# Decoder layer on one core: value products of the second attention issued in pairs of local and side

## The chip, the cores and the metric

The kernel runs on one core of a Trainium2 chip. The time is device microseconds of one execution on that core, taken as the median of several runs. Engines are named TensorE (PE in the profile; PEld is its weight load), VectorE (DVE), ScalarE (ACT), GpSimd (POOL) and SyncE (SP).

## What is computed

One decoder layer with norms behind each part, on 4 sequences of 512 tokens of width 256, in float32:

```
x = layernorm(x + attention(x))                 # causal, one head of 256
x = layernorm(x + block_sparse_attention(x, ctx, ctx))
x = layernorm(x + mixture_of_experts(x))        # 8 experts, 2 per token, and a shared one
```

The second attention is the one that matters here. It has 16 heads of 16 columns. The 512 tokens are 4 blocks of 128. Its output is a sum of two softmax results: one of each query block with its own key block, one of each query block with its own, the left and the right block (a window of three):

```
loc_p   = softmax(Qb @ Kb^T * 0.25);            out  = loc_p @ Vb
cross_p = softmax(Qb @ Kwindow^T * 0.25);       out += cross_p @ Vwindow
```

## The kernel before, in words

The program is written engine by engine: each engine has its own instruction stream, in order, and streams meet only at semaphores (`wait_ge` and `then_inc`). There is no planner; the order in the code is the order of issue.

For each of the 4 sequences the second attention is done in two halves of 8 heads. The heads of a half make two stages. The first stage, `a`, computes scores only to find maxima: for each of 16 units (4 head pairs by 4 query blocks) two first scores, matmuls of 256 or 384 columns (L1826), into PSUM banks 0 and 1 or 2 and 3 in turn; VectorE reduces them to maxima (L1214). The second stage, `c`, which belongs to an earlier half, computes the probabilities again in transposed form: for each of 16 units a local score of 256 columns (L1848) into PSUM bank 4 and a side score of 256 or 512 columns (L1854) into bank 5. A unit is a head pair and a key block `i`; blocks 0 and 3 have one neighbour (256 columns), blocks 1 and 2 have two (512). ScalarE takes the exponential of the local score (L802) and then that of the side score (L805), both into the SBUF tile `pT`. Two units, an even and an odd one, make a pair `m` with the four heads of one value product: `pv_local(m)` issues four matmuls of 32 rows of output (L1786, eight records in the trace) into bank 6, `pv_sides(m)` another four (L1800) into bank 7, 128 or 256 columns wide.

The function `half` of TensorE runs stage `a` of one half beside stage `c` of another: in each unit `u` it issues the first scores of `u`, then the local and the side score of `u`, then one value product: behind even units the local one of pair `u // 2 - 1`, behind odd units the side one of the same pair. The last pair comes behind the loop. The first call has a stage `a` alone, then seven calls have both, and the last has a stage `c` alone. When both stages run, a local or side score of unit `u` waits for the exponential of unit `u - 1` from the same bank; when stage `c` runs alone, the banks alternate and it waits for that of unit `u - 2`.

```
old = u - 1 if a is not None else u - 2
waits = old >= 0 or (a is not None and full)
if waits:
    pe.wait_ge(s["b_exp"], 2 * (UNITS * c + old) + 1)
```

Around it: `pv_done` counts the pairs of value products. ScalarE's exponentials of pair `m` wait for pair `m - 2`; ScalarE copies bank 6 to `oT` (behind the exponentials of unit 9, and at the end), VectorE copies bank 7 (L1190, behind the maximum of unit 9, and at the end). Value products of pairs 0 and 4 wait for the copies of what stood in their bank (`oc_out` for the local ones, `os_out` for the side ones). In some halves VectorE also computes norms or pieces of a shift (L1195, L1199) between the maxima. Behind a half come projections, the first attention, and at the end of the program the shared expert and the routed experts, which the change does not touch.

Of the kernel before, what the change touches and what calls it, by code (L numbers as in the profile page):

```python
# [29 lines left out]
P = 128  # L30
B, S, D = 4, 512, 256
T = B * S
NT = S // P
# [4 lines left out]
HALF = HEADS // 2  # L38
PT_BANK = (4, 5, 6, 7)
QK_BANK = (6, 4, 7, 5)  # L40
UNITS = 16
# [28 lines left out]
PAIRS = HALF // 2  # L70
KEY_DMAS = 3
LATE_DMAS = 2 * 3
# [3 lines left out]
def side_blocks(i):  # L76
    return [n for n in (i - 1, i + 1) if 0 <= n < NT]


def build(nc, x_d, xT_d, cT_d, w_d, brow_d, bcol_d, gate_w_d, gate_b_d,  # L80
          w1_d, b1T_d, w2_d, b2_d, ws1_d, bs1T_d, ws2_d, bs2_d, out_d):
    ctx = ExitStack()
    with ctx:
        def sb(name, shape, dt=F, stack=ctx):
            return stack.enter_context(nc.sbuf_tensor(name, shape, dt))

        def sem(name):
            return ctx.enter_context(nc.semaphore(name))
# [35 lines left out]
        q_stack = sb("q_stack", [P, HEADS, S], FR, att)  # L124
        W_s.append(sb("w2_s", [P, 4, 2, KD, D], FR, att))
        k_stack = sb("k_stack", [P, HEADS // 2, S], FR, att)
# [115 lines left out]
        ps = ctx.enter_context(nc.psum_tensor("ps", [P, 8, 512], F))  # L242
# [15 lines left out]
        s = {n: sem("s_" + n) for n in names}  # L258
# [5 lines left out]
        stacked = [sem(f"s_stacked{h}") for h in range(2)]  # L264
        stacked_late = sem("s_stacked_late")
# [1306 lines left out]
        def _(pe):  # L1572
            def keep_clock(n, w=None, bank=5):

                w = W_s[1][:, 0, 0, :, :].rearrange("p k n -> p (k n)") if w is None else w
                for _ in range(n):
                    nc.tensor.matmul(ps[:, bank, :], w[:, 0:P], w, start=True, stop=True)  # L1577
# [27 lines left out]
            def project1_piece(at):  # L1605

                for m in (at, at + 1):
                    j, k, (x, y) = m // 6, m % 6 // 3, PARTS[m % 3]
                    last = nc.tensor.matmul(ps[:, 4 + j, :], W_s[0][:, 0, x, k, j * P:(j + 1) * P], a_s[:, y, k, :],
                                            start=m % 6 == 0, stop=m % 6 == 5)  # L1610
                if m % 6 == 5:
                    last.then_inc(s["qk1_ps"], 1)
# [166 lines left out]
            def half(b, a, c, ha, hc, full, v2=None, done=None, flip=0, ahead=None):  # L1779
                def pv_local(m):  # L1780
                    g, i = m // NT, m % NT
                    pe.wait_ge(s["b_exp"], 2 * (UNITS * c + 2 * m + 2) - 1)
                    if i == 0 and (full or g):
                        pe.wait_ge(s["oc_out"], 2 * c + g)
                    for j in range(4):
                        nc.tensor.matmul(ps[32 * j:32 * j + 32, 6, i * P:(i + 1) * P],  # L1786
                                         v_aug[:, i, hc * HALF + 4 * g + j, :],
                                         pT[:, m % 2, j // 2, (j % 2) * P:(j % 2 + 1) * P],
                                         start=True, stop=True, skip_group_check=True)

                def pv_sides(m):
                    g, i = m // NT, m % NT
                    sides = side_blocks(i)
                    pe.wait_ge(s["b_exp"], 2 * (UNITS * c + 2 * m + 2))
                    if i == 0 and (full or g):
                        pe.wait_ge(s["os_out"], 2 * c + g)
                    w = len(sides) * P
                    for j in range(4):
                        out = ps[32 * j:32 * j + 32, 7, :].rearrange("p (n q) -> p n q", q=P)[:, sides[0]:sides[-1] + 1:2, :]
                        last = nc.tensor.matmul(  # L1800
                            out, v_aug[:, i, hc * HALF + 4 * g + j, :],
                            pT[:, m % 2, j // 2, 2 * P + (j % 2) * w:2 * P + (j % 2 + 1) * w].rearrange("p (n q) -> p n q", q=P),
                            start=i == 0, stop=True, skip_group_check=True)
                    last.then_inc(s["pv_done"], 1)

                if c is not None:
                    pe.wait_ge(s["masks"], 4)
                    pe.wait_ge(s["aug_in"], 16 * (c + 1))
                for u in range(UNITS):
                    if a is not None:  # L1810
                        p, n = u // NT, u % NT
                        k0, nb = max(n - 1, 0), 3 if 0 < n < NT - 1 else 2
                        if u == 0:
                            pe.wait_ge(stacked[ha], 16 * (KEY_DMAS + (LATE_DMAS if ha else 0)) * (b + 1))
                        if ha and u == UNITS // 2:
                            pe.wait_ge(stacked_late, 16 * LATE_DMAS * (b + 1))
                        if not ha and u < 2:
                            pe.wait_ge(s["sel_act"], 2 * b + u + 1)
                            pe.wait_ge(s["sel_dve"], 2 * b + u + 1)
                        if done is not None and u < 2:  # L1820
                            if u or flip:
                                pe.wait_ge(s["ln_res"], done - 1 + u)
                        if u >= 2:
                            pe.wait_ge(s["a_red"], UNITS * a + u - 1)
                        for j in range(2):
                            m = nc.tensor.matmul(ps[:, 2 * ((u + flip) % 2) + j, 0:nb * P],  # L1826
                                                 q_stack[0:96, ha * HALF + PAIRS * j + p, n * P:(n + 1) * P],
                                                 k_stack[0:96, ha * (HALF // 2) + p, k0 * P:(k0 + nb) * P],
                                                 start=True, stop=True)
                        m.then_inc(s["a_ps"], 1)  # L1830
                        if ahead is not None and u < UNITS - 6:
                            keep_clock(1)
                        elif ahead is not None:
                            if u == UNITS - 6:
                                pe.wait_ge(s["xa_split"], 2 * ahead + 2)
                            project1_piece(2 * (u - UNITS + 6))
                    if c is not None:
                        g, i, p = u // 8, (u // 2) % NT, hc * (HALF // 2) + 2 * (u // 8) + u % 2
                        bank = 2 if a is None and u % 2 else 4

                        old = u - 1 if a is not None else u - 2
                        waits = old >= 0 or (a is not None and full)
                        if waits:
                            pe.wait_ge(s["b_exp"], 2 * (UNITS * c + old) + 1)
                        sides = side_blocks(i)
                        at = hc * HALF + p % PAIRS
                        qv = q_stack[:, at:at + PAIRS + 1:PAIRS, :]
                        nc.tensor.matmul(ps[:, bank, 256:512].rearrange("p (h q) -> p h q", h=2),  # L1848
                                         k_stack[0:100, p, i * P:(i + 1) * P], qv[0:100, :, i * P:(i + 1) * P],
                                         start=True, stop=True).then_inc(s["b_ps"], 1)  # L1850
                        if waits:
                            pe.wait_ge(s["b_exp"], 2 * (UNITS * c + old) + 2)
                        w = 2 * len(sides) * P
                        nc.tensor.matmul(ps[:, bank + 1, 0:w].rearrange("p (h n q) -> p h n q", h=2, q=P),  # L1854
                                         k_stack[0:98, p, i * P:(i + 1) * P],
                                         qv[0:98, :, :].rearrange("p h (n q) -> p h n q", q=P)[:, :, sides[0]:sides[-1] + 1:2, :],
                                         start=True, stop=True).then_inc(s["b_ps"], 1)
                        if u == 2 and v2 is not None:
                            pe.wait_ge(s["v2_out"], v2)
                        if u >= 2:  # L1860
                            (pv_local, pv_sides)[u % 2](u // 2 - 1)
                if c is not None:
                    pv_local(UNITS // 2 - 1)
                    pv_sides(UNITS // 2 - 1)
# [260 lines left out]
```

## Time and profile before

| | us |
|---|---|
| median of 3 runs | 779.57 |
| lowest and highest | 776.71, 779.90 |
| profiled execution, first to last instruction | 785.6 |
| TensorE busy in it | 725.9 (92%) |
| VectorE busy | 518.3 (66%) |
| ScalarE busy | 411.1 (52%) |
| GpSimd busy | 257.9 (33%) |

The profiled execution is one execution with the hardware profiler on; its time stands only as its span, and it lies above the median of the timed runs. Busy shares are averages over stages with different limits. Ends of matmuls are modelled, so what a matmul costs is read from one start to the next.

### The profile page before, as it was taken

The page shows a single profiled execution, that of the slowest core. Times are in us where ns is not written, and L with a number is a line of the kernel's source. Part 1 is how long each engine was busy: PE and PEld are TensorE (multiplying, and loading weights), DVE is VectorE, ACT ScalarE, POOL GpSimd, SP SyncE. Part 2 cuts the span into 40 slices and gives each one's busy share as a digit, 9 for nine tenths or more (in the row PEclk, how much of TensorE's full clock was granted, in tenths as well). Part 3 has the DMA queues.
Part 4 walks back from the last instruction along what each step waited for, and adds up shares of the span by engine and source line. Part 5 has one row for each costly group of instructions (what it writes and reads, how often), then busy time and mean ns, then how long its engine had stood idle before and what let it go on. Part 6 is the DMA issues. An engine that isn't in the chain of part 4 may idle for free.

```text
span 785.6 us, 15903 instructions
## 1 busy us (share of the span) xinstructions
PE 725.9 (92%) x4982; PEld 598.1 (76%) x4983; DVE 518.3 (66%) x946; ACT 411.1 (52%) x966; POOL 257.9 (33%) x231
## 2 busy tenths in 40 slices
PE   7688999999999999999999499999999999999981
PEld 5666766877686757659998398888888888888870
DVE  3758788788878776666874257566666665665672
ACT  1231556556645663564241144666766766666652
POOL 5663212052215101200247522333333333333262
PEclk9989999999999999999999599999999999999995
DMA  9742332404040524005500217881221221221261
GB/s 293 11 147 50 63 88 66 86 28 125 26 83 27 148 84 85 6 10 207 182 28 15 17 34 255 269 242 34 40 36 31 40 39 28 40 40 27 35 200 41
DMA packets 53386, 64.89 MB, mean 83 GB/s; under 512 B 16096, under 2 KB 42464, under 8 KB 52448
## 3 DMA queue, kind: packets, MB, share of 16 engines
q1 hardware_dynamic: 44896, 53.82, 25.6%
q0 software_dynamic: 8448, 10.53, 7.9%
q8 instruction: 25, 0.41, 0.2%
q14 instruction: 17, 0.14, 0.1%
HBM read 46.16 MB, written 18.03 MB: 82 GB/s over the span
## 4 chain that ended last, share of the span: by engine, by line
PE 80%; DVE 8%; issue 5%; DMA 2%; POOL 2%; ACT 2%; POOLq 0%; DVEq 0%; SPq 0%; ACTq 0%
PE ps L273 35%; PE ps L2037 15%; PE ps L1826 6%; PE ps L2022 4%; PE ps L1800 3%; PE ps L1854 3%; PE ps L1786 3%; PE ps L1848 2%; PE ps L1875 2%; PE ps L1582 1%; DMA row_sum<-yw,tab_f 1%; PE ps L1997 1%; PE ps L1577 1%; PE ps L1769 1%; DVE mx L1214 1%
## 5 line engine op out<-in xcount | busy, mean ns | idle before, releaser
L2037 PE MATMUL ps<-we,hT 128*128 x624 | 141.2, 379 | 0.1
L2037 PEld LDWEIGHTS ps<-we,hT 128*128 128x128 f32 x624 | 115.6, 190 | 14.7 <-issue 0.5
L1214 DVE TENSOR_REDUCE mx<-ps 128x4 f32<-128x512 f32 (+1 forms) x128 | 103.4, 818 | 20.4 <-PE ps L1826 19.1
L639 POOL DMA_INDIRECT row_sum<-yw,tab_f x36 | 57.1, 1587 | 157.2 <-issue 133.4
L908 ACT ACTIVATE hT<-ps,b1T 128x128 f32<-128x128 f32 x312 | 84.9, 384 | 42.0 <-PE ps L2022 42.0
L1455 DVE COPY hp<-ps 128x512 f32<-128x512 f32 x78 | 53.7, 691 | 56.5 <-PE ps L273 56.5
L802 ACT ACTIVATE pT<-ps 128x256 f32<-128x256 f32 x128 | 49.2, 385 | 68.9 <-PE ps L1848 59.4
L1826 PE MATMUL ps<-k_stack,q_stack 96*128 96x256 f32 (+1 forms) x256 | 69.4, 352 | 2.7 <-DVE res L1082 1.5
L273 PE MATMUL ps<-xT_s,ws_s 128*128 128x256 f32 x384 | 54.3, 293 | 12.0 <-issue 11.7
L972 DVE TENSOR_TENSOR home_even<-we,home_even 128x1024 fp32r<-128x1024 f32 x40 | 47.2, 1221 | 23.5 <-ACT home_even L689 23.5
L805 ACT ACTIVATE pT<-ps 128x256 f32<-128x256 f32 (+1 forms) x128 | 62.3, 487 | 0.1
L1826 PEld LDWEIGHTS ps<-k_stack,q_stack 96*128 96x128 f32 x256 | 38.7, 188 | 29.7 <-issue 19.3
L273 PEld LDWEIGHTS ps<-xT_s,ws_s 128*128 128x128 f32 x384 | 49.9, 197 | 14.9 <-issue 14.9
L972 DVE TENSOR_TENSOR home_odd<-we,home_odd 128x1024 fp32r<-128x1024 f32 x38 | 44.8, 1221 | 24.5 <-ACT home_odd L689 24.5
L273 PE MATMUL ps<-home_even,xT 128*128 128x512 f32 x240 | 59.9, 398 | 0.0
L273 PE MATMUL ps<-home_odd,xT 128*128 128x512 f32 x228 | 57.8, 402 | 0.0
L851 ACT ACTIVATE h_full<-ps,b1T 128x256 f32<-128x256 f32 x64 | 26.1, 475 | 59.1 <-PE ps L273 31.3
L273 PEld LDWEIGHTS ps<-home_even,xT 128*128 128x128 f32 x240 | 43.6, 188 | 8.4
L689 ACT ACTIVATE home_even<-we 128x1024 fp32r x40 | 40.1, 1049 | 18.7 <-PE ps L273 9.2
L273 PE MATMUL ps<-ws_s,h_s 128*128 128x256 f32 x384 | 49.3, 289 | 0.4 <-DVE h_s L972 0.3
L273 PEld LDWEIGHTS ps<-ws_s,h_s 128*128 128x128 f32 x384 | 48.2, 198 | 0.9 <-issue 0.5
L611 POOL DMA_INDIRECT xs<-x_rows,tab_f x39 | 40.3, 1033 | 25.3 <-PE ps L1997 13.5
(264 smaller groups left out, 1354.5 us busy)
## 6 DMA issues: line engine op xcount, KB each, us to landing
we<-in_w SPq DMA_DIRECT2D x16, 1024.0 KB
k_stack<-k_rows SPq DMA_DIRECT2D x24, 256.0 KB, 4.9
k_rows<-k_s SPq DMA_DIRECT2D x16, 256.0 KB, 2.1
q_stack<-q_rows SPq DMA_DIRECT2D x48, 64.0 KB, 5.4
x_raw<-in_xT SPq DMA_DIRECT2D x4, 512.0 KB, 4.7
XW<-in_x SPq DMA_DIRECT2D x4, 512.0 KB, 8.7
c_raw<-in_cT SPq DMA_DIRECT2D x4, 512.0 KB, 5.1
q_rows<-q_s SPq DMA_DIRECT2D x8, 256.0 KB, 2.7
```

Source lines behind the costliest of these rows:

```text
L273: m = nc.tensor.matmul(out, lhs(a), rhs(b), start=first and n == 0, stop=last and n == 2, skip_group_check=check)
L611: pool.indirect_dma_start(out=xs[:, q, :], out_offset=None, in_=x_rows, in_offset=bass.IndirectOffsetOnAxis(ap=rows_of_tile[:, t:t + 1], a ...
L639: pool.indirect_dma_start(out=row_sum, out_offset=bass.IndirectOffsetOnAxis(ap=rows_of_tile[:, t:t + 1], axis=0), in_=yw[:, q, :], in_offs ...
L689: nc.scalar.activation(out, in_, ACT.Copy).then_inc(s[name], 1)
L802: nc.scalar.activation(pT[:, m % 2, u % 2, 0:2 * P], ps[:, bank, 256:512], ACT.Exp, scale=SCALE2)\
L805: nc.scalar.activation(pT[:, m % 2, u % 2, 2 * P:2 * P + w], ps[:, bank + 1, 0:w], ACT.Exp, scale=SCALE2).then_inc(s["b_exp"], 1)
L908: last = nc.scalar.activation(hT[:, c, :], ps[:, 4 + c // 4, (c % 4) * P:(c % 4 + 1) * P], ACT.Gelu, bias=b1T[:, bass.ds(e * NH + c, 1)])
L972: nc.vector.tensor_tensor(out, full, hi.bitcast(F), ALU.subtract).then_inc(s[name], 1)
L1214: nc.vector.tensor_reduce(mx[:, i, 2 * p:2 * p + 2, r0:r0 + nb], ps[:, 2 * ((u + flip) % 2):2 * ((u + flip) % 2) + 2, 0:nb * P].rearrange( ...
L1455: nc.vector.tensor_copy(hp[:, c * 512:(c + 1) * 512], ps[:, 2 + c, :]).then_inc(s["h_out"], 1)
L1826: m = nc.tensor.matmul(ps[:, 2 * ((u + flip) % 2) + j, 0:nb * P], q_stack[0:96, ha * HALF + PAIRS * j + p, n * P:(n + 1) * P], k_stack[0:9 ...
L2037: m = nc.tensor.matmul(ps[:, 6, 0:D], hT[:, c, :], w[:, bass.ds(e, 1), KD * HID + c * D:KD * HID + (c + 1) * D].rearrange("p o n -> p (o n)"),
```

## The change

The bodies of the loop's two parts become the functions `first_scores(u)` and `probabilities(u)`, word for word. What differs is the order behind them: the local and the side value product of a pair are both issued behind the even unit, and none behind an odd unit.

```diff
                 for u in range(UNITS):
                     if a is not None:
-                        p, n = u // NT, u % NT
...
+                        first_scores(u)
                     if c is not None:
-                        g, i, p = u // 8, (u // 2) % NT, hc * (HALF // 2) + 2 * (u // 8) + u % 2
...
-                        if u >= 2:
-                            (pv_local, pv_sides)[u % 2](u // 2 - 1)
+                        probabilities(u)
+                        if u and u % 2 == 0:
+                            pv_local(u // 2 - 1)
+                            pv_sides(u // 2 - 1)
                 if c is not None:
                     pv_local(UNITS // 2 - 1)
                     pv_sides(UNITS // 2 - 1)
```

Both functions, `pv_local` and `pv_sides`, keep their waits and matmuls. No other engine's code is changed.

## Rows read from the trace of the kernel before

**Rows 1.** The page: its span, and the shares of the chain that ended last.
```profile
span 785.6 us, 15903 instructions
...
PE 80%; DVE 8%; issue 5%; DMA 2%; POOL 2%; ACT 2%; POOLq 0%; DVEq 0%; SPq 0%; ACTq 0%
```

**Rows 2.** Windows: stretch and length, busy by engine, clock, DMA share, GB/s; first half.
```profile
85.70:105.50 19.80, 19.30 (x194) 12.16 (x192) 17.14 (x34) 12.89 (x33) 5.29 (x3) 1.00 0.01 1
```

**Rows 3.** Timeline of TensorE, units 1 and 2: start, us, line, out<-in, shape, count.
```profile
87.32 0.28 PE L1848 MATMUL ps<-q_stack,k_stack 100*128 100x256 f32 x1
87.44 0.29 PE L1854 MATMUL ps<-q_stack,k_stack 98*128 98x256 f32 x1
87.56 0.52 PE L1826 MATMUL ps<-k_stack,q_stack 96*128 96x384 f32 x2
88.08 0.38 PE L1848 MATMUL ps<-q_stack,k_stack 100*128 100x256 f32 x1
88.35 0.49 PE L1854 MATMUL ps<-q_stack,k_stack 98*128 98x512 f32 x1
88.78 0.43 PE L1786 MATMUL ps<-pT,v_aug 128*32 128x128 f32 x8
```

**Rows 4.** Timeline of ScalarE, the exponentials of unit 1; idle before in brackets.
```profile
87.64 0.38 ACT L802 ACTIVATE pT<-ps 128x256 f32<-128x256 f32 x1 [0.69 <-PE ps L1848]
87.92 0.38 ACT L805 ACTIVATE pT<-ps 128x256 f32<-128x256 f32 x1
```

**Rows 5.** Timeline of ScalarE, last half, the wide exponential of unit 3.
```profile
339.23 0.59 ACT L805 ACTIVATE pT<-ps 128x512 f32<-128x512 f32 x1
```

**Rows 6.** Timeline of TensorE, units 3, 9, 10 and 13 to the end.
```profile
89.48 0.28 PE L1848 MATMUL ps<-q_stack,k_stack 100*128 100x256 f32 x1
...
96.85 0.29 PE L1848 MATMUL ps<-q_stack,k_stack 100*128 100x256 f32 x1
...
98.47 0.43 PE L1786 MATMUL ps<-pT,v_aug 128*32 128x128 f32 x8
...
102.13 0.64 PE L1800 MATMUL ps<-pT,v_aug 128*32 128x256 f32 x8
102.70 0.62 PE L1826 MATMUL ps<-k_stack,q_stack 96*128 96x384 f32 x2
103.16 0.29 PE L1848 MATMUL ps<-q_stack,k_stack 100*128 100x256 f32 x1
103.28 0.28 PE L1854 MATMUL ps<-q_stack,k_stack 98*128 98x256 f32 x1
103.49 0.43 PE L1786 MATMUL ps<-pT,v_aug 128*32 128x128 f32 x8
103.85 0.50 PE L1826 MATMUL ps<-k_stack,q_stack 96*128 96x256 f32 x2
104.19 0.28 PE L1848 MATMUL ps<-q_stack,k_stack 100*128 100x256 f32 x1
...
105.22 0.43 PE L1800 MATMUL ps<-pT,v_aug 128*32 128x128 f32 x8
```

**Rows 7.** Chain that ended last, the last local product of the first half.
```profile
105.16 0.22 PE ps L1786 x8
```

**Rows 8.** Timelines of ScalarE and VectorE: the output copies behind unit 9.
```profile
97.72 0.60 ACT L689 ACTIVATE oT<-ps 128x512 f32<-128x512 f32 x1
...
97.92 0.68 DVE L1190 COPY oT<-ps 128x512 f32<-128x512 f32 x1
```

**Rows 9.** Timeline of TensorE, fourth of the seven halves, first scores of unit 6.
```profile
204.75 0.62 PE L1826 MATMUL ps<-k_stack,q_stack 96*128 96x384 f32 x2 [0.41 <-DVE mx L1214]
```

**Rows 10.** Timeline of TensorE, last half, the scores of unit 3.
```profile
338.52 0.39 PE L1848 MATMUL ps<-q_stack,k_stack 100*128 100x256 f32 x1
338.75 0.39 PE L1854 MATMUL ps<-q_stack,k_stack 98*128 98x512 f32 x1
```

**Rows 11.** Windows, columns as in the second group: a stretch with a stage `a` alone.
```profile
60.00:65.00 5.00, 4.06 (x17) 2.54 (x17) 4.87 (x6) 0.00 (x0) 4.89 (x3) 1.00 0.00 0
```

More of the change, by code:

```diff
@@ L1804, in pv_sides, with first_scores @@
                     last.then_inc(s["pv_done"], 1)
+                def first_scores(u):
+                    p, n = u // NT, u % NT
+                    k0, nb = max(n - 1, 0), 3 if 0 < n < NT - 1 else 2
+                    if u == 0:
+                        pe.wait_ge(stacked[ha], 16 * (KEY_DMAS + (LATE_DMAS if ha else 0)) * (b + 1))
+                    if ha and u == UNITS // 2:
+                        pe.wait_ge(stacked_late, 16 * LATE_DMAS * (b + 1))
+                    if not ha and u < 2:
+                        pe.wait_ge(s["sel_act"], 2 * b + u + 1)
+                        pe.wait_ge(s["sel_dve"], 2 * b + u + 1)
+                    if done is not None and u < 2:
+                        if u or flip:
+                            pe.wait_ge(s["ln_res"], done - 1 + u)
+                    if u >= 2:
+                        pe.wait_ge(s["a_red"], UNITS * a + u - 1)
+                    for j in range(2):
+                        m = nc.tensor.matmul(ps[:, 2 * ((u + flip) % 2) + j, 0:nb * P],
+                                             q_stack[0:96, ha * HALF + PAIRS * j + p, n * P:(n + 1) * P],
+                                             k_stack[0:96, ha * (HALF // 2) + p, k0 * P:(k0 + nb) * P],
+                                             start=True, stop=True)
+                    m.then_inc(s["a_ps"], 1)
+                    if ahead is not None and u < UNITS - 6:
+                        keep_clock(1)
+                    elif ahead is not None:
+                        if u == UNITS - 6:
+                            pe.wait_ge(s["xa_split"], 2 * ahead + 2)
+                        project1_piece(2 * (u - UNITS + 6))
@@ new lines, in probabilities @@
+                def probabilities(u):
+                    g, i, p = u // 8, (u // 2) % NT, hc * (HALF // 2) + 2 * (u // 8) + u % 2
+                    bank = 2 if a is None and u % 2 else 4
+                    old = u - 1 if a is not None else u - 2
+                    waits = old >= 0 or (a is not None and full)
+                    if waits:
+                        pe.wait_ge(s["b_exp"], 2 * (UNITS * c + old) + 1)
+                    sides = side_blocks(i)
+                    at = hc * HALF + p % PAIRS
+                    qv = q_stack[:, at:at + PAIRS + 1:PAIRS, :]
+                    nc.tensor.matmul(ps[:, bank, 256:512].rearrange("p (h q) -> p h q", h=2),
+                                     k_stack[0:100, p, i * P:(i + 1) * P], qv[0:100, :, i * P:(i + 1) * P],
+                                     start=True, stop=True).then_inc(s["b_ps"], 1)
+                    if waits:
+                        pe.wait_ge(s["b_exp"], 2 * (UNITS * c + old) + 2)
+                    w = 2 * len(sides) * P
+                    nc.tensor.matmul(ps[:, bank + 1, 0:w].rearrange("p (h n q) -> p h n q", h=2, q=P),
+                                     k_stack[0:98, p, i * P:(i + 1) * P],
+                                     qv[0:98, :, :].rearrange("p h (n q) -> p h n q", q=P)[:, :, sides[0]:sides[-1] + 1:2, :],
+                                     start=True, stop=True).then_inc(s["b_ps"], 1)
+                    if u == 2 and v2 is not None:
+                        pe.wait_ge(s["v2_out"], v2)
@@ L1810, in half @@
                     if a is not None:
-                        p, n = u // NT, u % NT
[L1812 to L1819, printed above, removed]
@@ L1820, in half @@
-                        if done is not None and u < 2:
-                            if u or flip:
-                                pe.wait_ge(s["ln_res"], done - 1 + u)
-                        if u >= 2:
[L1824 to L1836, printed above, removed]
-                    if c is not None:
-                        g, i, p = u // 8, (u // 2) % NT, hc * (HALF // 2) + 2 * (u // 8) + u % 2
[L1839 to L1860, printed above, removed]
-                            (pv_local, pv_sides)[u % 2](u // 2 - 1)
```

## The prediction

> **What bounds the kernel now.** I read the page first: its span line and the shares of the chain that ended last [rows 1]. TensorE holds 80% of that chain, so a change in its order must be judged by what TensorE does next, not by busy shares. Then the windows: the change touches the second attention's halves that turn probabilities into products. There are eight. Seven run 16 units of first scores beside them, the last has none. The first of the seven takes 19.80 us with TensorE busy for 19.30 us at a granted clock of 1.00 [rows 2]. So TensorE sets the pace, and an idle tenth of a microsecond in a unit is lost.
>
> Last I read that half in order of time, matmul by matmul, as starts: an end is modelled, while the distance to the next start is what a group costs. L is the local score (L1848), S the side score (L1854), FS the first scores (L1826), PL and PS the local and side value products (L1786, L1800).
>
> The rows to look at closest are the units 1 and 2 of the half, because no value product stands between them: the order that the change makes elsewhere. L(1) starts at 87.32, L(2) at 88.08, S(2) at 88.35, that is 1.03 us after L(1) [rows 3]. TensorE's own work up to there is 0.72 us or less (L and S 0.12 each, FS 0.36, L 0.12; the last two from the rows further down). The rest is ScalarE: its exp for L(1) starts 0.32 us after L(1), its exp for S(1) 0.60 us after and lasts 0.38 us [rows 4]; 0.60 + 0.38 = 0.98, and S(2) follows 0.05 us behind. L and S have one PSUM bank each in these halves, so S of a unit can't start before the exp of the last unit's S is done. With 512 columns that exp takes 0.59 us [rows 5], which makes 0.60 + 0.59 + 0.05 = 1.24 us. So an odd unit followed straight by an even one costs at least **1.03 us from L to S, or 1.24 us where S is 512 wide** (units 2 to 5 and 10 to 13). In other pairs now, a value product stands in that gap and covers ScalarE.
>
> **The change, part by part.** The two new functions only hold the old instructions; first scores and probabilities keep their order and waits. PL stays where it is. The moved step is PS: its four products (eight records), its waits on the exp and on `os_out`, and the `pv_done` increment. It goes from behind unit 2m+3 to behind PL of unit 2m+2, for m from 0 to 6; the last pair stands together already. No DMA moves. Earlier `pv_done` buys nothing: exps that wait for it come two pairs later, and the two output copies on ScalarE and VectorE stand behind the work of unit 9 and the end in their own order.
>
> *What leaving PS out of odd units gives.* TensorE then goes S, FS, L, S. It would need 0.12 + 0.24 + 0.36 + 0.12 = 0.84 us at most from L(odd) to S(even) (S256 to FS is 0.12 [rows 3]; FS384 0.46 behind a product [rows 6], less about 0.1 of refilling). The bounds of 1.03 and 1.24 end later, so S(even) waits.
>
> *What adding PS to even units costs.* PL is 0.22 us when PS follows [rows 7], then PS to FS is 0.36 us for 128 columns (as PL to FS, 103.49 to 103.85) or 0.57 for 256 columns (102.13 to 102.70), then FS to L 0.34 for 256 and 0.46 for 384 columns [rows 6]. S to PL is 0.43 us behind a wait with 512 columns [rows 3], and 0.21 + 0.10 = 0.31 with 256 (103.28 to 103.49, and 0.10 for the restart behind a wait, an estimate: the wide 0.43 less 0.32, which is the narrow 0.21 and 0.11 for 256 columns more).
>
> New time from L(odd) to L(next odd):
> 3 to 5: 1.24 + 0.43 + 0.22 + 0.57 + 0.46 = 2.92
> 5 to 7: 1.24 + 0.31 + 0.22 + 0.57 + 0.34 = 2.68
> 7 to 9: 1.03 + 0.31 + 0.22 + 0.36 + 0.46 = 2.38
> 9 to 11: 2.60, below
> 11 to 13: as 3 to 5, 2.92
> 13 to 15: as 5 to 7, 2.68
>
> *Units 9 to 11* meet two more waits. ScalarE copies `oT` behind the exps of unit 9 and PL(4) waits for it: it stands at 98.47 = L(9) + 1.62, 0.15 behind the copy's end, and stays there. PS(4) waits for VectorE's copy of the sides, which now has slack because PS(4) comes a unit later; its end is 97.92 + 0.68 = 98.60 = L(9) + 1.75 [rows 8]. With the same 0.15, PS(4) comes at L(9) + 1.90, and L(11) at 1.90 + 0.36 + 0.34 = 2.60. While TensorE stands there, FS(11) stands behind PS(4), and VectorE's maximum of unit 11 behind that.
>
> The sum from L(3) to L(15) is 2.92 + 2.68 + 2.38 + 2.60 + 2.92 + 2.68 = 16.18 us; now it is 104.19 - 89.48 = 14.71 us [rows 6]. That is +1.47. Ahead of unit 3 PS(0) adds 0.22 with nothing taken away. At the end nothing is won: PS(7) starts at 105.22, 1.03 us behind L(15), already ScalarE's bound. Together **+1.69 us for a half**.
>
> *All halves.* Five of the seven look like this one. In the other two VectorE also has pieces of the shift and runs late: the first scores of unit 6 wait 0.41 us for it [rows 9]. That wait is paid already, so I take 1.69 - 0.41 = 1.28 us there. 5 x 1.69 + 2 x 1.28 = 11.0 us.
>
> *The last half* has two sets of banks, so L and S wait for exps two units back. Here TensorE could save: 48 removed group borders in all, six in this half. But PS(1) needs the exp of S(3), which ends at 339.23 + 0.59 = 339.82, 1.30 us behind L(3) at 338.52 [rows 5, 10], while TensorE would be there after 0.23 + 0.23 + 0.12 + 0.32 + 0.22 = 1.12 us (a wide S counted at 0.11 above a narrow one). Bounds: -2.0 (six borders at 0.34, below) and +1.7 (like the others). It stands nearer the second in wide pairs, and in narrow ones gains; I take +0.5.
>
> Sum: 11.0 + 0.5 = **11.5 us**. Against the profiled span of 785.6 us it is 797.1 us, a ratio of 1.0146; on the median of 779.57 us, which lies 6 us below that span, it gives **791.0 us**. Bounds on the likeliest: without the refilling tenth in six S of eight halves, 4.8 us less; with the two late halves not spared and the last at +1.7, 2 us more, and about 2 us if copies and exps come still later. So +6.5 to +15.5: 786 to 795 us.
>
> **Rivals.**
>
> *Faster: fewer switches between products of 32 columns and full ones decide.* The rows do show a price for each border. S256 to PL is 0.21 against 0.12 to FS, PL to FS 0.36 against 0.22 to PS [rows 3, 6, 7], and the first L behind a product 0.23 against 0.12 [rows 3, 10]: 0.09 + 0.14 + 0.11 = 0.34 us. Each half goes from 14 groups to 8, so 6 x 8 x 0.34 = 16.3 us would come back, 769.3 us of span, or 763.4 on the median. The point at which this decides: S(even) would have to be free at 0.84 us or less behind L(odd). Units 1 and 2 show 1.03 even at the narrow width, and wide ones are later. Break-even needs waits of no more than 0.34 us a pair; mine are 0.3 to 0.5, and 0.1 of refilling behind each. Chance 0.08. The Trainium skill states this as a rule (TensorEngine Tiling (Array Packing), Key Properties): changing the tiling mode drains TensorE. By it alone the merge would be the 16 us gain; the trace agrees that borders cost, and shows the wait that eats it.
>
> *No change: the two cancel.* If S(even) waited only for half of the difference because the exps of an odd unit come earlier than in units 1 and 2 (there ScalarE had stood idle for 0.69 us ahead of them [rows 4], so it was not late), the 1.7 us of a half would fall to about 0.2, 1 to 2 us in all: 780 to 782 us. The 0.32 us from L to exp would have to shrink, which no row shows. Chance 0.06.
>
> *Much slower: the clock falls.* With waits of 0.3 to 0.5 us in each pair TensorE is some 15% less dense. At half of 2.4 GHz the 19.3 us of one half [rows 2] would near 38 us, so one half alone would bring +19 us, some 810 us. Against it: from 60 to 65 us TensorE was busy for 4.06 of 5 us and the clock stayed at 1.00 [rows 11]. Chance 0.04.
>
> **How the numbers follow.** Forecast 0.82, faster 0.08, no change 0.06, clock 0.04. The predicted time is the forecast's. The 80% range widens its own 786 to 795 by 2 to 3 us on either side, since the three times before differ by 3.2 us: 783 to 798 us; it leaves out the drain rival and the clock rival, and most of the no-change one. Half a percent is 3.9 us, about the least that runs of this kernel can tell from no change. Slower by over 0.5%: 0.82 + 0.04 = 0.86; within: 0.06; faster: 0.08.
>
> **What the profile after would show.** If right: S of units 4, 6, 8, 10, 12, 14 starts 1.03 or 1.24 us behind the L ahead of it, TensorE's idle time there ends with ScalarE's L802 and L805; FS straight behind an odd S without the border; PL to PS 0.22; PS(4) waiting for VectorE's copy; L(3) to L(15) near 16.2 us. Wrong would be L(3) to L(15) under 14.7, S(even) within 0.9 us of L(odd), a clock under 1.00 in these halves, or time that moves outside them: stages behind a half should keep their lengths.

## The result, and the profile after

The changed kernel takes 789.12 us (median of 4 runs, 788.1 to 790.39) against 778.14 us for the kernel before (4 runs, 776.52 to 779.9). The ratio is 1.0144, 95% interval 1.0124 to 1.0164. It is slower, by 11.0 us; 1.0146 and 11.5 us were forecast.

The page of the changed kernel, its span and the shares of its chain:

```profile
span 787.0 us, 15903 instructions
...
PE 67%; DVE 11%; issue 7%; DMA 5%; ACT 5%; POOL 4%; DVEq 0%; POOLq 0%; SPq 0%; ACTq 0%
```

Against [rows 1] the span has grown by only 1.4 us, far less than the runs. The reason lies behind the halves: from the last value product to the end the profiled execution of before took 434.6 us and that of the changed kernel 424.5 us, 10 us less, and the first experiment below shows that these 10 us belonged to that one execution. So the halves are compared with each other, not the spans. ScalarE's share of the chain has gone from 2% to 5%, which is the first sign of where the time went.

TensorE in the first half, units 3 to 5; L is now L1845, S L1851, FS L1822, PL and PS still L1786 and L1800 (start, us, line, tiles, shape, count):

```profile
89.69 0.28 PE L1845 MATMUL ps<-q_stack,k_stack 100*128 100x256 f32 x1
89.81 0.40 PE L1851 MATMUL ps<-q_stack,k_stack 98*128 98x512 f32 x1
90.04 0.40 PE L1822 MATMUL ps<-k_stack,q_stack 96*128 96x256 f32 x2
90.44 0.38 PE L1845 MATMUL ps<-q_stack,k_stack 100*128 100x256 f32 x1
90.93 0.50 PE L1851 MATMUL ps<-q_stack,k_stack 98*128 98x512 f32 x1
91.36 0.43 PE L1786 MATMUL ps<-pT,v_aug 128*32 128x128 f32 x8
91.60 0.61 PE L1800 MATMUL ps<-pT,v_aug 128*32 128x256 f32 x8
92.15 0.62 PE L1822 MATMUL ps<-k_stack,q_stack 96*128 96x384 f32 x2
92.60 0.29 PE L1845 MATMUL ps<-q_stack,k_stack 100*128 100x256 f32 x1
```

S(4) starts at 90.93, 1.24 us behind L(3) at 89.69, the bound that units 1 and 2 had shown [rows 3]. What it waits for is the exponential of S(3), on ScalarE:

```profile
90.28 0.59 ACT L805 ACTIVATE pT<-ps 128x512 f32<-128x512 f32 x1
90.86 0.38 ACT L802 ACTIVATE pT<-ps 128x256 f32<-128x256 f32 x1
```

It ends at 90.87 and S(4) follows 0.06 us behind. All waits of TensorE's queue on ScalarE and VectorE from 85 to 365 us (us in total, times, longest), first of the changed kernel, then the row of before that answers to the first of them (85 to 352 us):

```profile
PEld ps L1845 <- ACT pT L802: 14.0, 53, 0.4
PEld ps L1786 <- ACT pT L802: 9.4, 28, 0.6
...
PEld ps L1822 <- DVE mx L1214: 8.7, 24, 0.6
PEld ps L1851 <- ACT pT L805: 7.9, 26, 0.3
```

```profile
PEld ps L1848 <- ACT pT L802: 5.8, 20, 0.4
```

L waits on ScalarE 53 times instead of 20, and the side score, which never had such a wait on record before, waits 26 times.

Units 9 to 11, TensorE first, then the two copies on ScalarE and VectorE that answer to [rows 8]:

```profile
97.67 0.29 PE L1845 MATMUL ps<-q_stack,k_stack 100*128 100x256 f32 x1
...
99.29 0.43 PE L1786 MATMUL ps<-pT,v_aug 128*32 128x128 f32 x8
99.57 0.43 PE L1800 MATMUL ps<-pT,v_aug 128*32 128x128 f32 x8
...
100.27 0.28 PE L1845 MATMUL ps<-q_stack,k_stack 100*128 100x256 f32 x1
```

```profile
98.54 0.60 ACT L689 ACTIVATE oT<-ps 128x512 f32<-128x512 f32 x1
```

```profile
98.74 0.68 DVE L1190 COPY oT<-ps 128x512 f32<-128x512 f32 x1
```

PL(4) stands at L(9) + 1.62 and PS(4) at L(9) + 1.90, behind the end of VectorE's copy at 99.42.

The windows, columns as in [rows 2]: the first half, and the last.

```profile
85.70:107.20 21.50, 20.01 (x194) 12.73 (x192) 17.05 (x34) 13.11 (x33) 4.32 (x3) 1.00 0.00 1
...
347.50:362.70 15.20, 13.59 (x165) 7.66 (x163) 10.21 (x9) 11.89 (x33) 0.00 (x0) 1.00 0.01 3
```

The clock stayed at 1.00. From its first L to its last value product each half has this length, read from the starts in the timeline (first profile of before; the halves that share VectorE with shift pieces are the second and the fourth):

| half | 1 | 2 | 3 | 4 | 5 | 6 | 7 | last | sum |
|---|---|---|---|---|---|---|---|---|---|
| before | 19.25 | 19.32 | 19.35 | 19.58 | 19.35 | 18.89 | 19.05 | 14.34 | |
| after | 20.93 | 20.91 | 20.94 | 20.94 | 20.95 | 20.58 | 20.75 | 14.71 | |
| more | 1.68 | 1.59 | 1.59 | 1.36 | 1.60 | 1.69 | 1.70 | 0.37 | 11.58 |

What stands between the halves takes 115.9 us in all before and 115.8 us after, so no time has moved there.

And the steps from one odd unit's L to the next, in the first half:

| step | 1 to 3 | 3 to 5 | 5 to 7 | 7 to 9 | 9 to 11 | 11 to 13 | 13 to 15 |
|---|---|---|---|---|---|---|---|
| before | 2.16 | 2.49 | 2.50 | 2.38 | 2.32 | 2.51 | 2.51 |
| forecast | 2.38 | 2.92 | 2.68 | 2.38 | 2.60 | 2.92 | 2.68 |
| after | 2.37 | 2.91 | 2.70 | 2.37 | 2.60 | 2.91 | 2.69 |

### The profile page after: what moved, and what is told of

Read it like the earlier page. It is cut to its first block, busy times and chain, and to the rows that moved or that the text cites. A ratio compares the mean times of both kernels' runs of the same rounds, so it can differ in the third digit from the quotient of the medians.

```text
span 787.0 us, 15903 instructions
## 1 busy us (share of the span) xinstructions
PE 723.2 (92%) x4982; PEld 598.3 (76%) x4983; DVE 517.1 (66%) x946; ACT 412.4 (52%) x966; POOL 256.1 (33%) x231
## 4 chain that ended last, share of the span: by engine, by line
PE 67%; DVE 11%; issue 7%; DMA 5%; ACT 5%; POOL 4%; DVEq 0%; POOLq 0%; SPq 0%; ACTq 0%
PE ps L273 27%; PE ps L2044 15%; PE ps L2029 4%; PE ps L1822 4%; PE ps L1800 3%; POOL slot_rows L606 3%; PE ps L1851 2%; PE ps L1786 2%; ACT pT L805 2%; PE ps L1845 2%; PE ps L1882 2%; DMA slot_rows<-XW,slot_tab 2%; ACT pT L802 1%; PE ps L1582 1%; DMA row_sum<-yw,tab_f 1%
## 5 line engine op out<-in xcount | busy, mean ns | idle before, releaser
L1822 PE MATMUL ps<-k_stack,q_stack 96*128 96x256 f32 (+1 forms) x256 | 65.4, 337 | 2.9 <-DVE res L1082 1.5
L273 PE MATMUL ps<-home_even,xT 128*128 128x512 f32 x240 | 59.9, 398 | 0.0
L1822 PEld LDWEIGHTS ps<-k_stack,q_stack 96*128 96x128 f32 x256 | 41.0, 189 | 24.7 <-DVE mx L1214 11.9
L273 PE MATMUL ps<-home_odd,xT 128*128 128x512 f32 x228 | 57.8, 402 | 0.0
L1851 PE MATMUL ps<-q_stack,k_stack 98*128 98x256 f32 (+1 forms) x128 | 48.2, 379 | 2.7
L273 PEld LDWEIGHTS ps<-home_even,xT 128*128 128x128 f32 x240 | 43.6, 188 | 8.4
L273 PE MATMUL ps<-ws_s,h_s 128*128 128x256 f32 x384 | 48.9, 288 | 0.0
L273 PE MATMUL ps<-xT_s,ws_s 128*128 128x256 f32 x384 | 48.2, 285 | 0.0
L273 PEld LDWEIGHTS ps<-ws_s,h_s 128*128 128x128 f32 x384 | 48.1, 197 | 0.0
L689 ACT ACTIVATE home_odd<-we 128x1024 fp32r x38 | 38.1, 1049 | 18.7 <-issue 10.4
L273 PEld LDWEIGHTS ps<-home_odd,xT 128*128 128x128 f32 x228 | 41.4, 188 | 8.5
```

The lines of the kernel that those rows point to most:

```text
L273: m = nc.tensor.matmul(out, lhs(a), rhs(b), start=first and n == 0, stop=last and n == 2, skip_group_check=check)
L689: nc.scalar.activation(out, in_, ACT.Copy).then_inc(s[name], 1)
```

## The experiments

The theory: a merged pair of value products wins some 0.34 us of borders, and loses more, because the side score of the following even unit must wait for ScalarE's exponential of the odd unit. The main rival: the merged order costs by itself (side products behind local ones, another place of the products), and ScalarE has no part in it.

**e0_before_again.** The kernel before without an edit.

> The kernel before, unchanged, for a second profile. In the first one TensorE stood idle for 11.7 us with no releaser shown in the shared expert's matmuls (line 273, xT_s and ws_s). If that is a matter of the one execution, the stretch shows none of it here and the span comes to about 776 us, 11 us below the changed kernel's 787.0; the halves keep their lengths (L(3) to L(15) of the first near 14.7 us). If it belongs to the kernel, it stands again and the span is near 785.

Measured: 778.75 us, with a span of 776.6 us. Waits of TensorE's queue in the shared expert, 360 to 480 us, first profile of before and then this one:

```profile
PEld ps L273 <- issue: 15.4, 20, 1.9
```

```profile
PEld ps L1997 <- issue: 7.1, 1, 7.1
```

The 15.4 us without a releaser are gone, so they belonged to that one execution. They are gaps of 0.2 to 1.5 us between the matmuls of L273, from 428 us on; the granted clock was 0.50 there from 432.5 to 453.0 us, and in this second profile only from 455.7 to 462.5 us. What made the gaps stays open. In their place TensorE waits 7.1 us for gathered rows ahead of the routed experts, as the changed kernel does (7.1 us too). The first half's steps are those of before to 0.02 us. Between these two profiles the span grows by 787.0 - 776.6 = 10.4 us. The eight halves grow by 10.5 us (150.2 to 160.7 us), and what stands between and behind them by 0.0 and 0.4 us. With 11.58 us against the first profile, the 11.0 us of the runs lie between.

**e1_short_before and e2_short_after.** Both orders with ScalarE's work cut from unit 6 on. They leave out part of the softmax: only the first 64 columns of each exponential are computed, the rest of `pT` holds older values.

```diff
+                        few = P // 2 if m >= 3 else 2 * P
-                        nc.scalar.activation(pT[:, m % 2, u % 2, 0:2 * P], ps[:, bank, 256:512], ACT.Exp, scale=SCALE2)\
+                        nc.scalar.activation(pT[:, m % 2, u % 2, 0:few], ps[:, bank, 256:256 + few], ACT.Exp, scale=SCALE2)\
                             .then_inc(s["b_exp"], 1)
                         act.wait_ge(s["b_ps"], at + 2)
-                        nc.scalar.activation(pT[:, m % 2, u % 2, 2 * P:2 * P + w], ps[:, bank + 1, 0:w], ACT.Exp,
+                        few = P // 2 if m >= 3 else w
+                        nc.scalar.activation(pT[:, m % 2, u % 2, 2 * P:2 * P + few], ps[:, bank + 1, 0:few], ACT.Exp,
```

> Order of before. From unit 6 of each half on, the exponentials are taken of 64 columns instead of 256 or 512, and the rest of pT keeps old values: ScalarE's work is cut, TensorE's is the same. Both theories: TensorE is the bound in this order, so the steps from L(7) on keep their 2.38, 2.32, 2.51 and 2.51 us in the halves without late VectorE, and the time is that of before within 3 us.

> Changed order, exponentials cut as in the run above from unit 6 on. Theory (the loss is the side score waiting for the exponential of the odd unit): from unit 7 on the wait is gone and the merged products give back their borders, so the steps 7 to 9, 11 to 13 and 13 to 15 fall from 2.38, 2.92 and 2.68 to about 2.04, 2.17 and 2.17 us, below the order of before with the same cut; 9 to 11 stays near 2.60 because of VectorE's copy, and the steps of units 1 to 7 stay at 2.92 and 2.70. Total close to before, within 3 us. Rival (the side products behind the local ones are the cost themselves, and ScalarE has nothing to do with it): the steps stay at 2.9 and 2.7 us and the total stays 10 us or more above before.

Measured: the order of before 776.73 us, 0.9986 (0.9968 to 1.0003); the changed order 780.25 us, 1.0025 (1.0002 to 1.0048). Steps in the first half:

| step | 3 to 5 | 5 to 7 | 7 to 9 | 9 to 11 | 11 to 13 | 13 to 15 |
|---|---|---|---|---|---|---|
| e1, order of before | 2.49 | 2.50 | 2.38 | 2.30 | 2.39 | 2.50 |
| e2, changed order | 2.92 | 2.69 | 2.06 | 2.60 | 2.49 | 2.28 |

With whole exponentials (units 3 to 7) the changed order is slower in both columns. With short ones it falls under the order of before in 7 to 9 and 13 to 15, by 0.32 and 0.22 us. No instruction of TensorE differs between e2 and the change, so the loss there was ScalarE's. In whole runs the cut takes the changed order from 1.0144 to 1.0025, and the order of before only to 0.9986. One step of e1 missed its expectation: 11 to 13 fell from 2.51 to 2.39 us, so ScalarE holds up the order of before there by 0.12 us too. TensorE in e2, sixth half, units 13 to 15:

```profile
292.45 0.29 PE L1847 MATMUL ps<-q_stack,k_stack 100*128 100x256 f32 x1
292.57 0.39 PE L1853 MATMUL ps<-q_stack,k_stack 98*128 98x512 f32 x1
292.80 0.51 PE L1824 MATMUL ps<-k_stack,q_stack 96*128 96x384 f32 x2
293.15 0.28 PE L1847 MATMUL ps<-q_stack,k_stack 100*128 100x256 f32 x1
293.28 0.39 PE L1853 MATMUL ps<-q_stack,k_stack 98*128 98x256 f32 x1
...
294.72 0.29 PE L1847 MATMUL ps<-q_stack,k_stack 100*128 100x256 f32 x1
```

S(14) comes 0.83 us behind L(13), TensorE's own pace (0.84 in the prediction).

The 0.32 us of step 7 to 9 is not the price of a border. The two orders put side products of different widths into one odd step: from 7 to 9 the order of before has the wide PS(2) (256 columns) and the changed one the narrow PS(3) (128 columns), from 11 to 13 they have the narrow PS(4) and the wide PS(5). By the prediction's terms that is 0.21 us (0.57 less 0.36). A step from one even unit to the next holds the same instructions in both orders. L(8) to L(10) takes 2.29 us in e1 and 2.07 in e2, 0.22 us less, although S(8) in e2 stands 0.23 us behind L(8) where e1 has 0.12. So the price of the borders of one product, with nothing to hide it, is about 0.22 + 0.11 = 0.33 us, an estimate. The Trainium skill has the rule that the prediction held against the forecast (TensorEngine Tiling (Array Packing), Key Properties): a change of tiling mode drains TensorE. The 0.33 us agree with a price for each change: the gain exists, and the wait outweighs it.

The expectation missed on 11 to 13: 2.17 was expected, 2.49 came. 0.21 us of it is the wide PS(5), which it did not count. For the rest, even a 64-column exponential leaves S(12) at 0.83 us behind L(11) where TensorE's own pace would be 0.72. From L(12) to L(14), with the same instructions, e2 takes 2.62 us and e1 2.73, so the merge wins there. That 7 to 9 came as expected (2.06 for 2.04) is luck: the narrower product was not counted, and S(8) still waits (0.82 us behind L(7) where TensorE's own pace would be 0.60).

**e3_behind_odd.** Both products behind the odd unit.

```diff
-                        if u and u % 2 == 0:
+                        if u > 1 and u % 2:
                             pv_local(u // 2 - 1)
                             pv_sides(u // 2 - 1)
```

> Both products of a pair stand together behind the odd unit instead of the even one. Theory: the uncovered gap is now from an even to an odd unit of the same width, and the wait is 1.03 us (narrow) or 1.24 us (wide) from L(even) to S(odd). Steps from L(even) to the next L(even): 2 to 4 2.59, 4 to 6 2.92, 6 to 8 2.47, 8 to 10 2.38, 10 to 12 2.59, 12 to 14 2.92 us, 15.87 against 15.08 before; with the end, +1.0 us a half, and the last half some 0.5 to 1 us shorter since its side products find their exponentials done. Total +5 to +7 us against before, about half of the change's loss. Rival (merging the two products costs by itself, wherever they stand): the same +11 us as the change.

Measured: 1.0087 (1.0055 to 1.0120), a loss of 6.8 us, some of it the clock's (below). The steps from L(even) in the sixth half are 2.82, 2.92, 2.47, 2.38, 2.59, 2.92 us: five of six as worked out, and 2 to 4 longer by 0.23, because S(2) itself waits for the exponential of S(1), so that S(3) comes 1.47 us behind L(2) and not 1.24. The last half fell from 14.34 to 12.57 us. So the loss depends on where the merged products stand and on the widths of the uncovered units, which the rival can't give.

This kernel's executions spread from 781.8 to 800.7 us, and the longer ones have a lower mean clock: 0.941 to 0.959 in the four longest. The ratio leaves out three of these, but not the one of 791.95 us. The four shortest, 781.8 to 784.1 us at 0.976 to 0.978, lie 3.7 to 6.0 us above the 778.17 us of before, about the lower end of the +5 to +7 us expected. In the profiled one the clock fell at the start of the third half, which then lasted 29.48 us instead of about 20.5. Windows of 2 us there (columns as in [rows 2]):

```profile
166.00:168.00 2.00, 1.51 (x10) 1.06 (x8) 2.00 (x5) 1.03 (x4) 1.92 (x2) 1.00 0.00 0
...
168.00:170.00 2.00, 1.78 (x7) 1.03 (x6) 2.00 (x4) 1.54 (x5) 1.94 (x1) 0.91 0.00 0
...
170.00:172.00 2.00, 2.00 (x21) 1.42 (x21) 1.04 (x3) 0.60 (x1) 0.00 (x0) 0.50 0.00 0
```

TensorE was busy for 1.51 and 1.78 of 2 us, then the granted clock went from 2.4 to 1.2 GHz.

**e7_pair4_apart.** The change with one part undone: the side product of pair 4 stays behind unit 11.

```diff
                         if u and u % 2 == 0:
                             pv_local(u // 2 - 1)
+                        if u > 1 and u % 2 == (u in (10, 11)):
                             pv_sides(u // 2 - 1)
```

> The changed order, with the side product of pair 4 alone put back behind unit 11. Theory: PS(4) no longer waits for VectorE's copy, so the step 9 to 11 falls from 2.60 to 2.32 us, and 11 to 13 stays near 2.93 because its own side product PS(5) still stands in unit 12: -0.26 us a half, -2 us in all against the change, about 787 us. Rival (the copy is not what PS(4) waits for): 9 to 11 stays at 2.60 us.

Measured: 787.44 us, 1.0114 (0.0030 under the change's ratio; the two were not timed together, and the interval of 1.0079 to 1.0149 holds both, so the steps decide). Step 9 to 11 is 2.32 us in the first, sixth and seventh half and 2.22 or 2.23 in the four others, 11 to 13 2.91 to 2.93 us. The wait for VectorE's copy is confirmed as a term of its own.

**e5_first_in_pairs and e6_first_in_pairs_even.** If the uncovered gap is the fault, it could be filled with first scores: those of two units go together into the gap without products. e5 has the products behind the odd unit, e6 behind the even one (and behind the odd one in the last half).

```diff
+                    paired = a is not None and c is not None and u > 2
-                    if a is not None:
+                    if a is not None and not (paired and u % 2 == 0):
                         first_scores(u)
+                    if paired and u % 2 and u + 1 < UNITS:
+                        first_scores(u + 1)
...
-                        if u and u % 2 == 0:
+                        if u > 1 and u % 2:
                             pv_local(u // 2 - 1)
                             pv_sides(u // 2 - 1)
```

```diff
+                    paired = a is not None and c is not None and u >= 2
-                    if a is not None:
+                    if a is not None and not (paired and u % 2):
                         first_scores(u)
+                    if paired and u % 2 == 0:
+                        first_scores(u + 1)
...
-                        if u and u % 2 == 0:
+                        if u >= 2 and u % 2 == (a is None):
                             pv_local(u // 2 - 1)
                             pv_sides(u // 2 - 1)
```

> Both products behind the odd unit, and from unit 3 on the first scores of an odd and the next even unit are issued together ahead of the odd unit's local score. The gap from L(even) to S(odd) is then filled with two first scores (0.60 us) and the other gap with the products. Theory (ScalarE's wait of 1.03 or 1.24 us from L to S is what the merged order loses, the borders of 0.34 us are what it wins): steps from L(even) to L(even), 2 to 4 2.25, 4 to 6 2.46, 6 to 8 2.13, 8 to 10 1.92, 10 to 12 2.25, 12 to 14 2.46 us, 13.5 against 15.1 before, where VectorE does not bind; about -1.2 us a half, less where VectorE has norms or shift pieces, and -1.8 us in the last half: 768 to 773 us, faster than before. Rival (merged products cost by themselves): slower than before, 782 us or more.

> As the changed order, products behind the even unit, with the first scores of an even and the next odd unit issued together ahead of the even unit's local score, from unit 2 on; in the last half, which has no first scores, the products stand behind the odd unit. Theory: S(even) still comes 1.03 or 1.24 us behind L(odd), but the gap now holds both first scores, so they are gone from the other gap: steps from L(odd) to L(odd) 1 to 3 2.04, 3 to 5 2.46, 5 to 7 2.34, 7 to 9 1.92, 9 to 11 2.26 (the copies still bind), 11 to 13 2.46, 13 to 15 2.34 us; about -1.0 us a half where VectorE does not bind, -1.8 us in the last half: 769 to 774 us. Rival: 782 us or more.

Both expectations missed. e5 took 787.71 us, 1.0126 (1.0095 to 1.0157); e6 took 779.56 us, 1.0018 (0.9999 to 1.0037), no different from before. TensorE in the first half of e5:

```profile
90.36 0.50 PE L1822 MATMUL ps<-k_stack,q_stack 96*128 96x256 f32 x2 [0.36 <-DVE mx L1214]
...
100.35 0.51 PE L1822 MATMUL ps<-k_stack,q_stack 96*128 96x256 f32 x2 [0.89 <-DVE mx L1214]
```

and its waits on VectorE from 85 to 360 us:

```profile
PEld ps L1822 <- DVE mx L1214: 16.0, 17, 1.9
```

The second first score of a couple needs the bank whose maximum VectorE has only just been given (unit 4 that of unit 2), or one that stands behind VectorE's copy (unit 12). I had counted VectorE's throughput for a pair, not the delay behind it. Some of e5's loss is the clock's: it was 0.50 for 3.4 us in the second half and for 6.8 us in the fifth, which took 23.11 us where the third, at full clock, took 20.47. In e6 that wait is smaller (10.7 us), and the middle of a half is indeed a little shorter than before (L(3) to L(15) 14.40 to 14.53 us in five halves, against 14.71 to 14.78), but units 1 to 3 take 2.29 to 2.70 us instead of 2.15 to 2.27, and the two halves with shift pieces are near 16.05 us. That e5 is slower than 782 us is the number which the rival had named. Its mechanism isn't seen: steps 6 to 8 and 8 to 10, with no such wait, are 2.24 and 2.02 us in the first half, with the same merged products, where the change has 2.69 and 2.38. They too are 0.1 us above what was worked out (2.13 and 1.92).

**e8_last_half_only.** The order of before in the seven halves, merged products behind the odd unit in the last alone.

```diff
-                        if u >= 2:
+                        if u >= 2 and a is not None:
                             (pv_local, pv_sides)[u % 2](u // 2 - 1)
+                        elif u >= 2 and u % 2:
+                            pv_local(u // 2 - 1)
+                            pv_sides(u // 2 - 1)
```

> The kernel before, but in the last half, where the scores have two sets of banks and no first scores run beside them, both products of a pair stand behind the odd unit, so that a side product finds its exponential done. Theory: the seven other halves keep their lengths; the last half falls from 14.3 to 12.6 us as it did in the two runs with this placement, -1.8 us, about 0.23%: 776 to 777 us, at the edge of what five rounds tell from no change. Rival (what is won there is given back in the routing's chain behind it, since TensorE waits 7 us for the first gathered rows later): the half is shorter and the time the same.

Measured: 775.76 us, 0.9971 (0.9954 to 0.9989), faster than both kernels. The last half takes 12.56 us. Its units 4 to 6:

```profile
337.23 0.39 PE L1848 MATMUL ps<-q_stack,k_stack 100*128 100x256 f32 x1
337.46 0.39 PE L1854 MATMUL ps<-q_stack,k_stack 98*128 98x512 f32 x1
337.69 0.28 PE L1848 MATMUL ps<-q_stack,k_stack 100*128 100x256 f32 x1
337.81 0.46 PE L1854 MATMUL ps<-q_stack,k_stack 98*128 98x512 f32 x1
338.19 0.43 PE L1786 MATMUL ps<-pT,v_aug 128*32 128x128 f32 x8
338.44 0.61 PE L1800 MATMUL ps<-pT,v_aug 128*32 128x256 f32 x8
338.98 0.39 PE L1848 MATMUL ps<-q_stack,k_stack 100*128 100x256 f32 x1
```

PS comes 0.25 us behind PL with no wait, and the two units from L(4) to L(6) take 338.98 - 337.23 = 1.75 us, against 2.02 before with the same instructions. Behind the half the program takes 424.6 us, against 424.1 in the second profile of before, so most of the 1.8 us is kept. The median fell by 2.6 us, and the interval (0.9 to 3.6 us) holds the 1.8.

## Why the prediction was right

**The bound of 1.03 or 1.24 us** was read from the one place in the trace of before where the order of after already stood, units 1 and 2 [rows 3]. After the change the first half's S(4) stands at 1.24 us and its S(8) at 96.33, 1.03 us behind L(7) at 95.30. e2 shows that it is ScalarE's: with short exponentials S(14) falls to 0.83 us.

**The steps of a half** came out to 0.02 us, helped by two small errors that cancel (PL to PS is 0.24 us and not 0.22, PS to FS 0.34 or 0.55 and not 0.36 or 0.57), and with them the 1.69 us of the common half (1.59 to 1.70 measured). The wait of PS(4) for VectorE's copy at L(9) + 1.90 was exact, and e7 takes it away.

**The two halves with late VectorE** are the term that was mis-sized: 1.28 us each were taken, 1.59 and 1.36 came. Step 9 to 11 is 2.92 us there, not 2.60, since the copy for PS(4) stands behind VectorE's delay. On the second profile of before, whose late halves were 19.73 and 20.29 us, the same two cost only 1.18 and 0.65, so the error has no firm sign. The 0.41 us taken for both halves was read in one of them; in the other the step that holds that wait, 5 to 7, was only 0.19 us longer than in the first half (2.69 for 2.50).

**The last half** was +0.37 us where +0.5 was taken between bounds of -2.0 and +1.7. The one wait behind that choice is there, but no working gave the +0.5, and that it came so near is luck. L(3) and PS(1) in TensorE's timeline of the changed kernel stand 1.35 us apart, as worked out from the exponential:

```profile
349.91 0.39 PE L1845 MATMUL ps<-q_stack,k_stack 100*128 100x256 f32 x1
...
351.26 0.64 PE L1800 MATMUL ps<-pT,v_aug 128*32 128x256 f32 x8
```

**The base of the sum** was a span of which about 10 us came and went with that one execution. The sum stood because its terms are all differences inside the halves; the ratio would have been 1.0148 on the other span.

**The rivals.** The faster one had its price about right (0.34 us; some 0.33 in e2, 0.27 from L(4) to L(6) of e8's last half) and its condition wrong. The one of no change needed less than 0.32 us from L to its exponential; that of L(3) starts at 90.00, 0.31 us behind it. The clock rival did not come with the change, but it did in e3, and in e5 lightly (0.86 from 240 to 265 us). Its price was too high: about 9 us for a half (29.48 against 20.5), not 19; why was not taken apart.

Not settled: what makes the clock fall in some executions of e3 and in none of the four of the change (mean clocks of 0.970 to 0.976), whose halves have waits of the same size.

## What to carry to other kernels

Work that looks like filler between two dependent steps may be the cover for another engine's latency; before merging it, look for a place in the trace where it is already missing and read the bare distance there. Switches of the tensor engine between narrow and full products have a price (some 0.3 us here for each product that no longer stands alone between full ones), and merging pays only where each uncovered gap still has as much work as the exponential behind it takes, or where a second set of banks takes the wait away. When single steps of two orders are compared, choose such as hold the same work. When a gap is to be filled with something else, count the delay of what that needs, not only its engine's throughput.

## What the runs showed of the hardware

ScalarE's exponentials overlap: one of 256 columns lasts 0.38 us, but the next starts 0.28 us behind it [rows 4], which is what makes the bound 1.03 us and not 1.13. A first matmul behind a wait costs about 0.1 us more than in a row (S to PL 0.43 us against 0.32 or 0.33 for 512 columns). In e3 the granted clock of TensorE fell from 2.4 to 1.2 GHz at 169.6 us, near the start of a half in which unit 2 has no value product; in the 15 us ahead of it the longest idle time on TensorE's record is 0.49 us. It stayed at 1.2 GHz for 27.3 us, to just behind the half's end, though TensorE shows as busy for 23.85 of the last 23.9 us.
